# Masks of the last group laid ahead in the banks by two engines, low parts on VectorE, more banks, and a new order of steps

**Profile.** How to read it: one execution, slowest core, us unless ns; L and a number is a source line. 1 busy time by engine, 2 the same in 40 slices (tenths; PEclk the granted TensorE clock), 3 DMA queues, 4 the chain that set the end, 5 groups by cost and what they waited for, 6 DMA issues and landing times.

```text
span 366.1 us, 7946 instructions
## 1 busy us (share of the span) xinstructions
...
## 2 busy tenths in 40 slices
...
GB/s 270 380 134 172 245 192 20 111 59 173 272 173 86 17 8 107 149 209 247 83 182 5 13 68 282 178 205 62 106 21 35 1 141 108 103 6 0 2 0 57
DMA packets 26120, 42.86 MB, mean 117 GB/s; under 512 B 7437, under 2 KB 17817, under 8 KB 23777
## 3 DMA queue, kind: packets, MB, share of 16 engines
...
## 4 chain that ended last, share of the span: by engine, by line
PE 38%; DVE 27%; DMA 9%; POOL 9%; issue 7%; ACT 4%; SPq 4%; ACTq 0%; POOLq 0%; DVEq 0%
DVE x L931 6%; DMA ks<-scr_k 4%; PE bank_b L1212 4%; PE bank_a L1027 3%; PE bank_a L1029 3%; SPq L424 3%; DVE nma L854 3%; PE bank_a L1028 3%; PE bank_b L1034 3%; PE bank_b L1203 3%; DVE wL L996 2%; DVE x L948 2%; PE bank_a L1116 2%; PE bank_a L1147 2%; PE bank_b L1249 2%
## 5 line engine op out<-in xcount | busy, mean ns | idle before, releaser
L931 DVE CUSTOM_DVE_ANT_0 x<-bank_b,mraw 128x128 bf16<-128x128 f32 x256 | 56.0, 284 | 1.5 <-PE bank_b L1191 0.7
L721 ACT ACTIVATE bank_b<-mT 128x512 f32<-128x512 f32 x64 | 36.6, 610 | 15.8 <-DVE nmb L931 14.7
L854 DVE TENSOR_REDUCE nma<-bank_a 128x4 f32<-128x512 f32 x64 | 40.4, 681 | 5.4 <-PE bank_a L1116 5.1
L730 ACT ACTIVATE pa<-bank_a 128x512 f32<-128x512 f32 x64 | 35.3, 599 | 12.2 <-PE bank_a L1133 9.2
L738 ACT ACTIVATE pb<-bank_b 128x512 f32<-128x512 f32 x64 | 35.8, 601 | 8.1 <-PE bank_b L1203 4.6
L1027 PE MATMUL bank_a<-xH,wH 128*128 128x256 f32 x128 | 37.4, 292 | 1.0 <-DVE wL L996 1.0
L1029 PE MATMUL bank_a<-xH,wL 128*128 128x256 f32 x128 | 36.1, 282 | 0.0
L1028 PE MATMUL bank_a<-xL,wH 128*128 128x256 f32 x128 | 36.0, 281 | 0.0
L1041 PE MATMUL bank_a<-swT 128*128 128x512 f32 x101 | 32.2, 432 | 0.2 <-DVE nma L854 0.2
L595 POOL TENSOR_TENSOR qkp<-qr,qkp 128x512 bf16<-128x512 f32 x16 | 18.6, 1164 | 35.3 <-DVE qkp L850 35.3
L574 POOL TENSOR_SCALAR rsb<-mvb 128x1 f32<-128x1 f32 x16 | 3.7, 234 | 67.5 <-DVE mvb L820 67.5
...
## 6 DMA issues: line engine op xcount, KB each, us to landing
...
```

The lines of the kernel that those rows point to most:

```text
L721: act.activation(pb_bank(i, *of)[:].rearrange("p (r t) -> p r t", r=4), held, ACT.Copy).then_inc(*rb.is_laid(i, *of))
L730: act.activation(pa[:, n % NP, :], pa_bank(i, *step)[:], ACT.Exp, scale=HD ** -0.5).then_inc(*ra.is_empty(i, *step))
L854: dve.tensor_reduce(nma[:, b, 4 * j:4 * j + 4], pa_bank(i, *step)[:].rearrange("p (m t) -> p m t", m=KT), AX.X, ALU.max, negate=True).then ...
L931: last = dve.tensor_tensor_reduce(unread[:, part * P:(part + 1) * P], pb_bank(i, *step)[:, r * P:(r + 1) * P], mraw[:], -1.0, -LOWEST, ALU ...
```

**Timings so far.**

| | before |
|---|---|
| time, median of 3 | 369.23 us (368.95 to 371.44) |
| the profiled execution's own time | 367.91 us |
| its span | 366.1 us |
| busy, share of span: PE / DVE / ACT / POOL | 89% / 68% / 52% / 37% |
| chain that ended last, by engine | PE 38%, DVE 27%, DMA 9%, POOL 9%, issue 7%, ACT 4% |
| mean granted TensorE clock, share of full | 0.982 |

**Reference program.**

```python
x = layernorm(x + attn(x))                      # qkv = x @ W + b; softmax(q k^T / 4) v; @ ow + ob
scores = einsum('bsgrd,btgd->bgrst', xq, xk) / 4 + mask      # cross-attention, xk = xv = ctx
x = layernorm(x + einsum('bgrst,btgd->bsgrd', softmax(scores), xv))
routing = softmax(x @ gate_w.T)                 # 8 experts
y = (x * (routing @ in_scale)) @ sign(weight).T * (routing @ out_scale) + bias
x = layernorm(x + y)
```

**Modification.** In the last group every score block has its mask laid first by ScalarE (step `sm`, 16 of them), and VectorE takes the maximum of a block by one reduction, in a branch that the kernel before already holds. Of the transposed masks (`sd`) of the last group, ScalarE lays the even blocks and VectorE the odd ones. The low parts of the feed-forward's input (`zL`) of the last group are made by VectorE in step `os` instead of by GpSimd in step `is`. After A3.n1:1 thread B hands out six banks in turn, its own three and three of thread A's. The matmuls that nobody reads write to thread A's fourth bank there. ORDER is new throughout, and UNREAD with it. The tables are cut here to the part behind the last steps of thread A.

```diff
-    B2.n2:1 A3.ct:1 B2.ff:0 B2.cx:1 B3.ldx:0 A3.op:1 B2.rl:1 B2.rt:1 B2.rr:1 A3.n1:1 B2.n3:0 B3.ldc:1 B3.xt:1 B2.is:1
-    B3.s:0,0 B3.ldx:1 B2.os:1 B3.s:0,1 B3.s:0,2 B3.s:0,3 B2.ff:1 B3.s:0,4 B2.n3:1 B3.s:0,5 B3.s:0,6 B3.s:0,7 B3.s:1,0
-    B3.s:1,1 B3.s:1,2 B3.mt:0 B3.s:1,3 B3.s:1,4 B3.s:1,5 B3.s:1,6 B3.s:1,7 B3.sd:0,0 B3.sd:0,1 B3.st:0,0 B3.sd:0,2
-    B3.st:0,1 B3.mt:1 B3.sd:0,3 B3.sd:0,4 B3.st:0,2 B3.st:0,3 B3.sd:0,5 B3.sd:0,6 B3.st:0,4 B3.pv:0,0 B3.st:0,5
...
-    B3.rt:1 B3.rr:1 B3.os:0 B3.is:1 B3.ff:0 B3.os:1 B3.ff:1 B3.n3:0 B3.n3:1
+    B2.is:0 B2.n2:1 B3.ctx:1 A3.op:1 A3.n1:1 B2.os:0 B2.ff:0 B3.xt:1 B2.cx:1 B3.sm:0,0 B2.rl:1 B3.sm:0,1 B3.sm:0,2
+    B2.n3:0 B2.rt:1 B3.sm:0,3 B3.s:0,0 B3.s:0,1 B3.sm:0,4 B3.sm:0,5 B3.sm:0,6 B2.rr:1 B3.ldc:1 B3.s:0,2 B2.is:1
+    B3.s:0,3 B3.s:0,4 B3.ldx:1 B3.s:0,5 B3.s:0,6 B2.os:1 B2.ff:1 B3.sm:0,7 B3.s:0,7 B3.sm:1,0 B3.sm:1,1 B3.sm:1,2
+    B3.sm:1,3 B2.n3:1 B3.s:1,0 B3.s:1,1 B3.sm:1,4 B3.sm:1,5 B3.sd:0,0 B3.mt:0 B3.sd:0,1 B3.sm:1,6 B3.s:1,2 B3.s:1,3
+    B3.s:1,4 B3.s:1,5 B3.s:1,6 B3.sm:1,7 B3.s:1,7 B3.st:0,0 B3.st:0,1 B3.sd:0,2 B3.sd:0,3 B3.sd:0,4 B3.st:0,2
...
+    B3.cx:0 B3.ot:1,1 B3.rl:0 B3.rt:0 B3.rr:0 B3.n2:1 B3.cx:1 B3.is:0 B3.rl:1 B3.rt:1 B3.rr:1 B3.os:0 B3.is:1 B3.os:1
+    B3.ff:0 B3.ff:1 B3.n3:0 B3.n3:1
...
+LEFT = ("A", NG - 1, "n1", GB - 1)
...
+            turns = (0, 1, 2, 4, 5, 6) if former and place > left else (0, 1, 2)
             if thread in threads and unit[0] in LAID:
-                k, turn = turn % 3, turn + 1
-                assert whole[k]
+                while not whole[turns[turn % len(turns)]]:
+                    turn += 1
+                k, turn = turns[turn % len(turns)], turn + 1
...
-                k, turn = turn % 3, turn + 1
+                k, turn = turns[turn % len(turns)], turn + 1
...
     def wait_free(self, eng, i, *name):
-        n = self.before(i, name)
+        n, k = self.before(i, name), self.bank(i, *name)
         if n > 0:
-            eng.wait_ge(self.empty[self.bank(i, *name)], n)
+            eng.wait_ge(self.empty[k], n)
+        elif k > 3:
+            eng.wait_ge(self.former.empty[k - 4], self.former.uses[k - 4])
...
-                elif thread == "B" and name == "is":
+                elif thread == "B" and name == "is" and i < NG - 1:
                     b = step[1]
                     pool.wait_ge(zh_made[b], i + 1)
                     pool.tensor_tensor(tile("zL", i, b)[:], tile("zf", i, b)[:], tile("zH", i, b)[:].bitcast(F32), ALU.subtract).then_inc(zl_made[b], 1)
...
-                elif thread == "B" and name in LAID:
+                elif thread == "B" and name == "sm" or thread == "B" and name == "sd" and (i < NG - 1 or step[2] % 2 == 0):
...
+                elif thread == "B" and name == "sd" and i == NG - 1 and step[2] % 2 == 1:
+                    of = ("st", *step[1:])
+                    rb.wait_free(dve, i, *of)
+                    dve.tensor_copy(pb_bank(i, *of)[:].rearrange("p (r t) -> p r t", r=4),
+                                    mT[:].rearrange("p (o t) -> p o t", o=1).broadcast_to([P, 4, P])).then_inc(*rb.is_laid(i, *of))
...
+                elif thread == "B" and name == "os" and i == NG - 1:
+                    b = step[1]
+                    dve.wait_ge(zh_made[b], i + 1)
+                    dve.tensor_tensor(tile("zL", i, b)[:], tile("zf", i, b)[:], tile("zH", i, b)[:].bitcast(F32), ALU.subtract).then_inc(zl_made[b], 1)
...
-                    ra.wait_emptied(pe, NG - 1, "op", 1)
-                    unread(pa_bank(NG - 1, "op", 1)[:], (thread, i, *step))
+                    ra.wait_emptied(pe, NG - 1, "pv", GB - 1, 1)
+                    unread(pa_bank(NG - 1, "pv", GB - 1, 1)[:], (thread, i, *step))
```

More of the change, by code:

```diff
@@ L52 @@
 ORDER = steps("""
[L53 to L97, removed]
@@ L98 @@
-    B3.cp:1 A3.pv:1,5 A3.pv:1,6 B2.rr:0 B2.ot:1,1 A3.pv:1,7 B2.is:0 A3.ot:1,0 A3.ot:1,1 B3.xt:0 B2.os:0 B3.ctx:1
-    B2.n2:1 A3.ct:1 B2.ff:0 B2.cx:1 B3.ldx:0 A3.op:1 B2.rl:1 B2.rt:1 B2.rr:1 A3.n1:1 B2.n3:0 B3.ldc:1 B3.xt:1 B2.is:1
-    B3.s:0,0 B3.ldx:1 B2.os:1 B3.s:0,1 B3.s:0,2 B3.s:0,3 B2.ff:1 B3.s:0,4 B2.n3:1 B3.s:0,5 B3.s:0,6 B3.s:0,7 B3.s:1,0
-    B3.s:1,1 B3.s:1,2 B3.mt:0 B3.s:1,3 B3.s:1,4 B3.s:1,5 B3.s:1,6 B3.s:1,7 B3.sd:0,0 B3.sd:0,1 B3.st:0,0 B3.sd:0,2
-    B3.st:0,1 B3.mt:1 B3.sd:0,3 B3.sd:0,4 B3.st:0,2 B3.st:0,3 B3.sd:0,5 B3.sd:0,6 B3.st:0,4 B3.pv:0,0 B3.st:0,5
@@ L103 @@
-    B3.sd:0,7 B3.sd:1,0 B3.st:0,6 B3.st:0,7 B3.sd:1,1 B3.sd:1,2 B3.st:1,0 B3.pv:0,1 B3.st:1,1 B3.st:1,2 B3.ot:0,0
-    B3.sd:1,3 B3.ot:0,1 B3.sd:1,4 B3.st:1,3 B3.sd:1,5 B3.sd:1,6 B3.st:1,4 B3.pv:1,0 B3.sd:1,7 B3.st:1,5 B3.st:1,6
-    B3.st:1,7 B3.n2:0 B3.cx:0 B3.pv:1,1 B3.ot:1,0 B3.ot:1,1 B3.rl:0 B3.rt:0 B3.rr:0 B3.n2:1 B3.cx:1 B3.is:0 B3.rl:1
-    B3.rt:1 B3.rr:1 B3.os:0 B3.is:1 B3.ff:0 B3.os:1 B3.ff:1 B3.n3:0 B3.n3:1
-""")
-UNREAD = {('A', 0, 'v', 0): 1, ('A', 1, 'xt', 1): 1, ('A', 1, 'q', 0): 7, ('A', 0, 's', 0, 0): 4,
[17 rows of a table removed]
+    C0.small A0.xt:0 A0.xt:1 C0.w:0 C0.w:1 A0.lc C0.w:2 A0.q:0 A0.q:1 A0.ldq:0 A0.q:2 A0.q:3 A0.ldq:1 A0.v:0 A0.ldk:0
@@ new lines @@
+    B0.cp:0 A0.ldk:1 A0.v:1 A1.xt:0 A1.xt:1 B0.ctx:0 C0.vs C0.ow A1.q:0 A1.q:1 A0.s:0,0 A0.s:0,1 A0.s:0,2 C0.sign
+    C0.swt:1 A0.s:0,3 A0.s:0,4 A0.s:0,5 A0.s:0,6 A0.s:0,7 A0.s:1,0 C0.swt:0 C0.swt:2 A0.s:1,1 A0.s:1,2 A0.s:1,3
+    A0.mt:0 B0.cp:1 A0.s:1,4 C0.swt:3 A0.s:1,5 A0.s:1,6 A0.s:1,7 C0.vb A0.st:0,0 C0.mask A0.st:0,1 A0.mt:1 A0.st:0,2
+    A0.pv:0,0 A0.st:0,3 A0.pv:0,1 A0.st:0,4 C0.scales A0.st:0,5 A0.pv:0,2 A0.pv:0,3 A0.st:0,6 A0.st:0,7 A0.pv:0,4
+    A0.pv:0,5 A0.st:1,0 A0.pv:0,6 A1.ldq:0 A1.lc A0.pv:0,7 A0.st:1,1 A0.ot:0,0 A0.ot:0,1 A0.st:1,2 A0.pv:1,0 A0.st:1,3
@@ new lines @@
+    A0.pv:1,1 A0.st:1,4 A0.ct:0 A0.pv:1,2 A0.pv:1,3 A0.st:1,5 A0.pv:1,4 C0.rows B0.ldc:0 A0.st:1,6 A0.st:1,7 A1.ldq:1
+    A0.xb A0.op:0 A0.n1:0 A1.q:2 B0.xt:0 B0.ctx:1 A0.pv:1,5 A0.pv:1,6 A0.pv:1,7 A0.ot:1,0 A0.ot:1,1 A0.ct:1 B0.ldx:0
+    A1.q:3 A1.ldk:0 A0.op:1 A1.xb B0.s:0,0 B0.s:0,1 B0.s:0,2 A0.n1:1 A1.v:0 A1.ldk:1 B0.s:0,3 B0.s:0,4 B0.xt:1
+    B0.s:0,5 B0.s:0,6 B0.s:0,7 A1.v:1 A1.s:0,0 B0.sd:0,0 B0.sd:0,1 B0.mt:0 A1.s:0,1 A1.s:0,2 B0.sd:0,2 A2.xt:0 A2.xt:1
+    A1.s:0,3 A1.s:0,4 B0.st:0,0 A1.s:1,0 B0.ldc:1 B0.st:0,1 A1.s:1,1 A1.s:0,5 A1.s:0,6 B0.ldx:1 B0.sd:0,3 B0.sd:0,4
@@ new lines @@
+    B0.st:0,2 A1.s:0,7 B0.st:0,3 B0.sd:0,5 A1.s:1,2 B0.sd:0,6 B0.st:0,4 A1.s:1,3 B0.pv:0,0 A1.s:1,4 A1.mt:0 B0.sd:0,7
+    A1.s:1,5 B0.st:0,5 A1.s:1,6 A1.s:1,7 B0.st:0,6 B0.st:0,7 B0.ot:0,0 B0.s:1,0 B0.s:1,1 B0.pv:0,1 A1.mt:1 A1.st:0,0
+    B0.s:1,2 A1.st:0,1 B0.ot:0,1 A1.st:0,2 A1.st:0,3 A1.pv:0,0 A1.st:0,4 A1.pv:0,1 A1.pv:0,2 A1.pv:0,3 B0.s:1,3
+    B0.s:1,4 A1.st:0,5 A1.st:0,6 A1.st:0,7 B0.n2:0 A1.pv:0,4 A1.pv:0,5 A1.st:1,0 B1.cp:0 B0.s:1,5 B1.ctx:0 B1.ldc:0
+    A1.pv:0,6 B0.cx:0 B0.s:1,6 A1.pv:0,7 B0.s:1,7 B0.rl:0 B0.sd:1,0 A1.st:1,1 A1.pv:1,0 A1.ot:0,0 B0.rt:0 A1.ot:0,1
@@ new lines @@
+    A1.st:1,2 A1.pv:1,1 B0.mt:1 A1.st:1,3 A1.st:1,4 A1.st:1,5 A1.pv:1,2 A1.pv:1,3 B0.sd:1,1 B0.rr:0 A1.ct:0 A2.q:0
+    B0.st:1,0 B0.st:1,1 B0.sd:1,2 B0.sd:1,3 A2.q:1 B0.st:1,2 A2.ldq:0 B0.st:1,3 B0.is:0 A1.op:0 A1.n1:0 B0.sd:1,4
+    B0.sd:1,5 B0.os:0 B0.pv:1,0 B0.st:1,4 B0.st:1,5 B0.sd:1,6 B0.sd:1,7 B0.ff:0 B0.st:1,6 B0.st:1,7 B1.xt:0 B1.ldx:0
+    B0.pv:1,1 A1.st:1,6 B0.n3:0 B0.ot:1,0 B0.ot:1,1 A2.q:2 A2.q:3 B1.cp:1 A2.lc A1.st:1,7 A1.pv:1,4 B0.n2:1 A1.pv:1,5
+    A1.ot:1,0 A1.pv:1,6 A1.pv:1,7 A2.ldq:1 A1.ot:1,1 B0.cx:1 B1.s:0,0 B1.s:0,1 A1.ct:1 B1.ctx:1 B1.s:0,2 B1.s:0,3
@@ new lines @@
+    A2.ldk:0 B1.s:0,4 A1.op:1 B0.rl:1 B1.s:0,5 A2.ldk:1 B1.s:0,6 B0.rt:1 B1.s:0,7 A2.v:0 B0.rr:1 A1.n1:1 A2.s:0,0
+    B1.mt:0 B0.is:1 A2.s:0,1 A2.s:0,2 B1.xt:1 B0.os:1 B1.ldc:1 A2.s:0,3 A2.s:0,4 B0.ff:1 B1.sd:0,0 B1.sd:0,1 B1.sd:0,2
+    B1.st:0,0 B1.st:0,1 A2.s:0,5 B1.ldx:1 A2.s:0,6 B1.sd:0,3 B1.sd:0,4 A2.v:1 B0.n3:1 A2.s:0,7 B1.st:0,2 A2.s:1,0
+    B1.st:0,3 A2.s:1,1 B1.sd:0,5 B1.sd:0,6 B1.st:0,4 A2.s:1,2 B1.pv:0,0 A2.mt:0 A2.s:1,3 A2.s:1,4 B1.sd:0,7 B1.st:0,5
+    A2.s:1,5 A2.xb B1.st:0,6 A2.s:1,6 A2.s:1,7 B1.st:0,7 B1.ot:0,0 B1.s:1,0 B1.pv:0,1 B1.s:1,1 A2.st:0,0 A2.st:0,1
@@ new lines @@
+    A2.mt:1 B1.s:1,2 B1.ot:0,1 A2.pv:0,0 A2.st:0,2 A2.st:0,3 A2.st:0,4 B1.s:1,3 B1.s:1,4 B1.n2:0 A2.pv:0,1 A2.pv:0,2
+    A2.pv:0,3 A2.st:0,5 A2.st:0,6 A2.st:0,7 B1.s:1,5 A2.pv:0,4 A2.ot:0,0 A3.xt:0 A3.xt:1 A2.pv:0,5 B1.cx:0 A2.pv:0,6
+    B1.s:1,6 A2.pv:0,7 B1.rl:0 B1.s:1,7 A2.st:1,0 A2.st:1,1 B1.rt:0 A2.ot:0,1 A2.st:1,2 A2.pv:1,0 A2.pv:1,1 A2.st:1,3
+    A2.st:1,4 A2.pv:1,2 B1.rr:0 A2.ct:0 A2.pv:1,3 B1.mt:1 B2.cp:0 A2.st:1,5 B1.is:0 B1.os:0 A2.op:0 B1.sd:1,0
+    B1.sd:1,1 B1.sd:1,2 B2.ctx:0 B1.st:1,0 B1.st:1,1 B1.st:1,2 B1.sd:1,3 A2.n1:0 A3.q:0 B2.xt:0 B1.sd:1,4 B1.st:1,3
@@ new lines @@
+    B2.ldc:0 A3.q:1 B1.ff:0 B2.ldx:0 B1.sd:1,5 B1.st:1,4 B1.pv:1,0 B1.st:1,5 B1.sd:1,6 B1.sd:1,7 B1.n3:0 A3.ldq:0
+    A3.q:2 B1.st:1,6 B1.st:1,7 B1.ot:1,0 A3.q:3 A2.st:1,6 B1.pv:1,1 A2.pv:1,4 A2.pv:1,5 B2.cp:1 B2.s:0,0 A2.st:1,7
```

(3 more changed lines are left out.)

34 lines of the change are left out of this document (26 added, 8 removed), and 31 rows, old and new, of the table UNREAD.

**Estimate beforehand.** One engine at a time was taken to bound the last group after thread A: VectorE in scores, then ScalarE in exponentials. 2 + 4.9 + 0.6 = 7.5 us, less 1, gave 369.2 - 6.5 = 362.7 us (358.8 to 366.8).

**Outcome.** Faster: a run takes 1.4% less time than it did.

| | before | after |
|---|---|---|
| time, median, run side by side (4 runs each) | 370.08 us (368.95 to 371.44) | 364.61 us (362.44 to 366.99) |
| ratio to before, 95% interval | | 0.9864 (0.9818 to 0.9910) |
| the profiled execution's own time / its span | 367.91 / 366.1 us | 365.47 / 363.5 us |
| mean granted TensorE clock in it | 0.982 | 0.983 |
| last score maximum ends at | 323.4 us | 321.3 us |

The change saves 1.4%.

A forecast was written before the change was run, and what follows sets the result against it.

The forecast's parts named there:

- The score term: Last group's scores: one reduction of 0.72 us a block instead of 0.85 us, sixteen blocks saving about 2 us.
- The largest term: Last group's exponentials: eight transposed masks of 0.61 us go from ScalarE to VectorE, 4.9 us off.
- the 0.6 us that were set for masks laid before the scores end: Last group: more banks let the first one or two transposed masks be laid before the scores end, perhaps 0.6 us.
- The new order of the first 300 us: Steps of the first 300 us in new order: priced at zero, give or take 3 us.
- The forecast's strongest way to the other side: Scores wait for masks in ScalarE's queue, new order loses 3 us or so: about 371 us; chance of slower 0.05.
- The low parts on VectorE: Last group's feed-forward: changes little, since TensorE, in order, sets its end.

**Why the forecast was right, and which of its terms were not.**

The forecast was 362.7 us (358.8 to 366.8), faster; measured were 364.61 us, 5.5 less than the kernel before beside it. Direction and size hold, the split does not: a term that was too small and one that was much too large nearly made up for each other, and that is in part luck.

- Main cause: between thread A's last norm and the last score maximum VectorE has less to do, and waits less. A score block's maximum with the mask already laid takes it 0.60 us instead of 0.85 where blocks follow each other; over all 16 blocks that is 10.15 us of work instead of 13.82. With the new order up to the end of thread A and the old steps and mechanisms behind it (369.21 us) that stretch took 26.01 us, with VectorE busy 22.34; in the kernel after it took 22.50, with 19.86. These 3.5 us are most of the 4.0 by which the two traces differ from the norm on, and of 4.6 us between the medians (369.21 and 364.61).
- Where the 3.5 us show is not where the forecast had them. From the first to the last score maximum it is 17.12 us after and 17.30 with the old steps: the scores are no faster. It is the first maximum that starts earlier, 5.38 instead of 8.72 us behind the norm: ahead of it VectorE idles 0.2 instead of 2.9 us. Among the scores VectorE works 14.69 instead of 16.54 us and idles 2.4 instead of 0.8, since steps of the group of sequences before the last now stand between them: what the reductions spare is used up there. So the masks work through the order, and no run separates the two. The masks in two forms of the old order made the kernel slower (380.39 and 373.33 us); the new order without them took 376.66 us, but there the fused instructions wait for a store (5.7 us in the traced run). The order by itself, with the old instructions, would have to keep VectorE at work with hardly a break (22.34 us) to reach 22.50 us; that is an argument for the masks' part, not a measurement.
- The score term was set at 2 us, with 0.72 us for a reduction: too small by the work that VectorE is spared, 3.7 us. A single one takes 0.68 us, but its start overlaps the end of the one before.
- The largest term failed: 4.9 us for eight masks that VectorE lays instead of ScalarE, because ScalarE was busy 9.52 us of 10 among the exponentials. It did lose that work, but from the last score maximum to the last exponential there are 17.16 us instead of 17.51; the 0.6 us that were set for masks laid before the scores end lie within the same 0.35. Put alone into the kernel before, with its three banks, that part made it no faster (370.75 us); there VectorE also waits 3.7 us for a free bank. Behind the busy ScalarE lay a loop of nearly the same length: four exponentials fill four buffers, a product empties them, and the masks had filled the wait for it. Three turns of it took 14.70 us before, with 13 masks in them, and 14.64 us after, with 6. In the kernel after ScalarE waits 4.3 us for that product, where before it waited 0.6. With a second set of four buffers the stretch took 15.00 us, and with masks also moved into the wait 14.42 us, with the same work on ScalarE.
- Undoing that part in the kernel after, with all transposed masks laid by ScalarE again, cost 5.2 us (369.83 us), which looks like the 4.9 forecast. By its trace it is the new order that makes them so dear: six masks stand between two exponentials of a quad, that turn takes 7.25 us, and ScalarE still waits 4.6 us for the product. So the new order needs VectorE's share, though the share by itself brings nothing; other places for the six masks were not run.
- The new order of the first 300 us was priced at zero: right, 369.21 us with it alone. In the traces thread A ends 4.4 us earlier and the way from there to the last score maximum is 5.1 us longer, by work of the group before the last that moved behind it; a rest that puts this work among the scores, as in the kernel after, turns that into time.
- The forecast's strongest way to the other side, scores held up by masks that stand in ScalarE's queue behind work of the group before, is real and larger than it was priced: row masks in the old order with three banks took 380.39 us, with six banks and a longer lead, in the old rest, 373.33 us. The kernel after, with six banks and an order made for the masks, does not show these waits.
- The low parts on VectorE were said to change little. By the stages of the trace that is so (25.13 us to the end with GpSimd, 25.07 with VectorE); the medians differ by 2.1 us (366.70 with GpSimd), which is not explained.
